# Routed experts of a decoder layer: the first product computed transposed, from blocks of the expert's matrix as stationary operand

## The edit

`hidden` swaps its operands. The stationary operand is now a 128 x 128 block of the expert's matrix (input channels c by hidden channels f), and the moving operand is xT, 128 tokens wide. The bank then holds the product transposed: hidden channels on the partitions, tokens along the row, one 128-column part for each of four f. The three matmuls for each c are made for each f as well: 48 matmuls with 128 columns in place of 12 with 512. Gelu is elementwise and its instruction keeps its shape; its output already has the layout of hT, so the transposes of it go, with their semaphore, and ScalarE and VectorE split hT from the gelu output in SBUF and not from a PSUM bank. `result` is unchanged.

```diff
@@ -1348,7 +1348,7 @@
         added = sem("added")
         xT_ready, xT_high, xT_low = sem("r_xT_ready"), sem("r_xT_high"), sem("r_xT_low")
         h_ready, gelu_done = sem("r_h_ready"), sem("gelu_done")
-        hT_ready, hT_high, hT_low = sem("hT_ready"), sem("hT_high"), sem("hT_low")
+        hT_high, hT_low = sem("hT_high"), sem("hT_low")
         y_ready, y_done = sem("r_y_ready"), sem("r_y_done")
         pool_waits = sem("r_pool_waits")
         Q = SLOT_TILES
@@ -1420,15 +1420,15 @@
                 def h_high(i, k):
                     i, k = i + k // 8, k % 8
                     q = i * 8 + k
-                    act.wait_ge(hT_ready, q + 1)
+                    act.wait_ge(gelu_done, q + 1)
                     wait(act, y_ready, q - 1)
-                    nc.scalar.activation(hT[k % 2][:, 0], bank[4 + k % 2][:].rearrange("p (c t) -> p c t", c=KT), ACT.Copy).then_inc(hT_high, 1)
+                    nc.scalar.activation(hT[k % 2][:, 0], h_sb[k % 2].rearrange("p (c t) -> p c t", c=KT), ACT.Copy).then_inc(hT_high, 1)
 
                 def gelu(i, k):
                     i, k = i + k // 8, k % 8
                     q = i * 8 + k
                     act.wait_ge(h_ready, q + 1)
-                    wait(act, hT_ready, q - 1)
+                    wait(act, hT_low, q - 1)
                     nc.scalar.activation(h_sb[k % 2], bank[2 + k % 2][:], ACT.Gelu, scale=1.0 / WSCALE).then_inc(gelu_done, 1)
 
                 x_high(0, 0)
@@ -1461,7 +1461,7 @@
                     i, k = i + k // 8, k % 8
                     q = i * 8 + k
                     dve.wait_ge(hT_high, q + 1)
-                    nc.vector.tensor_tensor(hT[k % 2][:, 1], bank[4 + k % 2][:].rearrange("p (c t) -> p c t", c=KT), hT[k % 2][:, 0],
+                    nc.vector.tensor_tensor(hT[k % 2][:, 1], h_sb[k % 2].rearrange("p (c t) -> p c t", c=KT), hT[k % 2][:, 0],
                                             ALU.subtract).then_inc(hT_low, 1)
 
                 def y_out(i, k):
@@ -1499,15 +1499,6 @@
                         last = nc.tensor.transpose(bank[k % 2][:, c * P:c * P + P], xg[k][:, c * P:c * P + P], ident[:])
                     last.then_inc(xT_ready, 1)
 
-                def h_transposes(i, k):
-                    i, k = i + k // 8, k % 8
-                    q = i * 8 + k
-                    pe.wait_ge(gelu_done, q + 1)
-                    wait(pe, hT_low, q - 1)
-                    for c in range(KT):
-                        last = nc.tensor.transpose(bank[4 + k % 2][:, c * P:c * P + P], h_sb[k % 2][:, c * P:c * P + P], ident[:])
-                    last.then_inc(hT_ready, 1)
-
                 def expert_of(q):
                     return pe.value_load(tile_expert[0:1, bass.ds(q, 1)], min_val=0, max_val=NE - 1)
 
@@ -1526,7 +1517,16 @@
                     e = expert_of(q)
                     wait(pe, gelu_done, q - 1)
                     pe.wait_ge(xT_low, q + 1)
-                    expert_product(e, bank[2 + k % 2], xT[k % 4], 0).then_inc(h_ready, 1)
+                    x = xT[k % 4]
+                    for f in range(KT):
+                        fs = slice(f * P, f * P + P)
+                        hT_out = bank[2 + k % 2][:, fs]
+                        for c in range(KT):
+                            w_high, w_low = (experts[:, bass.ds(e * 2, 1), h, c, fs].rearrange("p o n -> p (o n)") for h in range(2))
+                            nc.tensor.matmul(hT_out, w_high, x[:, 0, c], start=(c == 0), stop=False)
+                            nc.tensor.matmul(hT_out, w_high, x[:, 1, c], start=False, stop=False)
+                            last = nc.tensor.matmul(hT_out, w_low, x[:, 0, c], start=False, stop=(c == KT - 1))
+                    last.then_inc(h_ready, 1)
 
                 def result(i, k):
                     i, k = i + k // 8, k % 8
@@ -1543,15 +1543,12 @@
 
                 def ordered(i, k):
                     hidden(i, k)
-                    if not (isinstance(i, int) and i * 8 + k == 0):
-                        h_transposes(i, k - 1)
                     if not (isinstance(i, int) and i * 8 + k + 2 >= Q):
                         x_transposes(i, k + 2)
                     if not (isinstance(i, int) and i * 8 + k < 2):
                         result(i, k - 2)
                 turns_all(pe, ordered)
                 result(0, Q - 2)
-                h_transposes(0, Q - 1)
                 result(0, Q - 1)
```

## What the kernel has to compute

```python
s_sel = jnp.take_along_axis(s, topk_idx, axis=1)          # the two chosen experts' scores, then normed to gates
h = jax.nn.gelu(jnp.einsum('nd,edh->neh', xf, ew1), approximate=False)   # (512 -> 512) for each expert
y = jnp.einsum('neh,ehd->ned', h, ew2)                                   # (512 -> 512)
routed_out = jnp.einsum('ned,ne->nd', y, comb)
return (shared_out + routed_out).reshape(B, T, C)
```

## Baseline

| what | value |
|---|---|
| time, median of 3 runs | 2425.03 us |
| the profiled execution: its time is given as the span from first to last instruction | 2417.2 us |
| TensorE busy over the span | 2125.0 us (88%) |
| VectorE, ScalarE, GpSimd busy | 1381.6, 1012.5, 571.9 us |
| mean granted TensorE clock | 0.962 |
| L1518, L1519, L1520 (both expert products), 576 matmuls each | 218.9 us busy each, 380 ns a matmul |
| L1508 (transposes of gelu), 288 of them | 43.3 us busy, 273 ns each |

### Its profile

How to read it: one execution, slowest core, us unless ns; L and a number is a source line. 1 busy time by engine, 2 the same in 40 slices (tenths; PEclk the granted TensorE clock), 3 DMA queues, 4 the chain that set the end, 5 groups by cost and what they waited for, 6 DMA issues and landing times. The chain is left out here.

```text
span 2417.2 us, 48487 instructions
## 1 busy us (share of the span) xinstructions
PE 2125.0 (88%) x17162; PEld 1268.5 (52%) x17163; DVE 1381.6 (57%) x2926; ACT 1012.5 (42%) x2024; POOL 571.9 (24%) x500
## 2 busy tenths in 40 slices
PE   4789898899899798988887719999999989999997
PEld 2556566556566566566565404444444445555553
DVE  4788778788788787787785552233222133333332
ACT  3766666556565565566564222111111122222221
POOL 2421020020110200201102037665200124444443
PEclk9999999999999899999998759999999999999999
DMA  4010010200200200102002091333211145444443
GB/s 169 2 39 2 20 72 2 92 2 2 91 2 2 92 2 33 60 2 74 1 1 73 1 177 57 88 124 127 81 44 43 52 118 88 87 87 87 87 87 57
DMA packets 81510, 140.49 MB, mean 58 GB/s; under 512 B 29625, under 2 KB 29625, under 8 KB 79265
## 3 DMA queue, kind: packets, MB, share of 16 engines
q1 hardware_dynamic: 59600, 86.37, 11.5%
q0 software_dynamic: 21712, 51.46, 10.5%
HBM read 84.98 MB, written 52.83 MB: 57 GB/s over the span
## 5 line engine op out<-in xcount | busy, mean ns | idle before, releaser
L524 ACT ACTIVATE probs<-score_bank,neg_max 128x128 f32<-128x128 f32 (+3 forms) x512 | 269.9, 527 | 146.9 <-DVE neg_max L661 142.3
L461 ACT ACTIVATE probsT<-probsT_bank 128x128 f16<-128x128 f32 (+3 forms) x512 | 224.2, 438 | 153.0 <-PE probsT_bank L840 151.0
L667 DVE TENSOR_TENSOR probsT<-probsT_bank,probsT 128x128 f16<-128x128 f32 (+3 forms) x512 | 248.2, 485 | 45.3 <-ACT probsT L461 41.2
L661 DVE TENSOR_REDUCE neg_max<-score_bank 128x1 f32<-128x128 f32 (+3 forms) x512 | 243.4, 477 | 39.9 <-PE score_bank L833 35.1
L402 POOL TENSOR_SCALAR rstd<-moments 128x4 f32<-128x4 f32 x24 | 6.4, 268 | 985.9 <-DVE moments L562 985.5
L840 PE MATMUL probsT_bank<-ident,probs 128*128 128x128 f32 x1280 | 232.3, 280 | 5.8 <-ACT probs L524 5.7
L1274 PE MATMUL ffn_bank<-experts,w 128*128 128x512 f16 x512 | 195.0, 381 | 34.2 <-PEq L999 34.2
L1518 PE MATMUL ffn_bank<-experts,w 128*128 x576 | 218.9, 380 | 4.4 <-DVE w L1457 2.8
L1519 PE MATMUL ffn_bank<-experts,w 128*128 x576 | 218.9, 380 | 0.0
L1520 PE MATMUL ffn_bank<-experts,w 128*128 x576 | 218.9, 380 | 0.0
L831 PE MATMUL score_bank<-latents,left 128*128 128x128 f16 (+3 forms) x512 | 155.9, 305 | 49.9 <-ACT probs L524 33.1
(11 more groups left out here) (278 smaller groups left out, 5389.1 us busy)
## 6 DMA issues: line engine op xcount, KB each, us to landing
experts<-in_ew POOLq DMA_DIRECT2D x13, 1024.0 KB, 5.8
x_in<-in_x SPq DMA_DIRECT2D x8, 1024.0 KB, 5.6
x_res<-in_x SPq DMA_DIRECT2D x8, 1024.0 KB, 7.9
x<-x_res SPq DMA_DIRECT2D x8, 1024.0 KB, 4.3
xn<-xn SPq DMA_DIRECT2D x8, 1024.0 KB, 4.4
xn_transposed<-xT SPq DMA_DIRECT2D x8, 1024.0 KB, 4.3
experts<-xn_transposed SPq DMA_DIRECT2D x8, 1024.0 KB, 5.0
experts<-x SPq DMA_DIRECT2D x8, 1024.0 KB, 5.6
```

Of the source, the lines that this page charges most:

```text
L461: return nc.scalar.activation(out, in_, ACT.Copy, scale=scale)
L524: nc.scalar.activation(probs[:, k % TT, 0:n], score_bank[k % 2][:, 0:n], ACT.Exp, bias=neg_max[:, k % STEPS:k % STEPS + 1], scale=1.0).the ...
L661: nc.vector.tensor_reduce(neg_max[:, k % STEPS:k % STEPS + 1], score_bank[k % 2][:, 0:n], AX_X, ALU.max, negate=True).then_inc(max_done, 1)
L667: nc.vector.tensor_tensor(probsT[:, j % 4, 1, 0:n], probsT_bank[j % 2][:, 0:n], probsT[:, j % 4, 0, 0:n], ALU.subtract).then_inc(pT_low, 1)
```

## A guess before measuring

The prediction took TensorE to bound the routed stage: 31.7 us saved on transposes less 9.4 us for extra weight loads gives 22.3 us saved, hence 2403 us, with a range from 2390 to 2470 us.

## On the chip

The edit cost 3.1% of the run time.

| | time, median | against the kernel before |
|---|---|---|
| before | 2424.92 us (2424.28 to 2426.32, 4 runs) | |
| after | 2500.45 us (2495.70 to 2502.07, 4 runs) | ratio 1.0308 (95% interval 1.0295 to 1.0320) |

The account below looks back on a forecast made before the run.

Parts of the forecast that it names:

- The sum is 31.7 - 9.4 = 22.3 us saved, a turn of about 5.75 us: Routed stage, 72 turns: 31.7 us saved by dropping one transpose set, 9.4 us lost to 48 weight loads replacing 12.
- The rate that it used: First product: 0.057 us for each 128-column matmul with its own load, from three such matmuls taking 0.17 us in attention.
- The prediction's own caveat: First product: 48 matmuls in succession, register addresses and doubled instructions might slow TensorE, to about 2483 us; slower: 0.26.
- a guessed rate of 0.08 us a matmul: Caveat's first product: estimate between 0.057 and 0.11 us, making the product 3.84 us and the turn 0.81 us longer.
- TensorE sets the pace: Routed stage: TensorE busy for all of a 100 us stretch, VectorE, ScalarE and GpSimd each for less than half.
- The array's own sum: TensorE's turn: 6.06 us before, less 0.44 us of transposes, plus 0.13 us for the new product, about 5.75 us.
- GpSimd has room for such a turn: Output adds in the routed stage: they follow VectorE with 3.19 us idle, so a turn of about 5.75 us fits.

Follow-up runs that it names:

- run 30: No label: 30 counts adds in "In that run 30 of them"; that run is the kernel before without the transposes of gelu, 2416.36 us.
- The run meant to show it: The changed kernel with the expert's number loaded into a register once, ahead of the turns, for both products of all tiles: 2403.19 us, ratio 0.9918.

## Afterwards

### Why the prediction was wrong

The prediction was 2403 us, faster; the kernel takes 2500.45 us, slower by 75.5 us and outside the range of 2390 to 2470 us.

**The main cause.** Every block of a matrix chosen by the expert's number needs its address computed in a register by TensorE's own sequencer, from 0.124 us after the one before in the trace. The old first product used 8 blocks, 128 x 512 each, the new one 32 of 128 x 128. In a turn that makes 40 with the second product's 8, where there were 16. With the two loads of the number (0.84 us each) the sequencer's turn became about 7.0 us by an estimate from its records, longer than the 5.71 us that the array needs, and the measured turn went from 6.053 to 7.102 us. With the blocks at fixed addresses (which leaves out the choice of the expert in the first product), and all 48 weight loads and matmuls kept, the kernel took 2402.66 us (a turn of 5.713 us). With 24 computed addresses in place of 32 it took 2434.59 us: 0.105 us by the turns of the trace, 0.114 us by the times, for each of the 576 that went.

**The step that failed** is "The sum is 31.7 - 9.4 = 22.3 us saved, a turn of about 5.75 us". It added up what the array executes and put the work of TensorE's sequencer at nothing. The rate that it used came from the attention stage, where addresses are fixed and the row of matmuls is three long. The sequencer's work is what set the turn: 7.102 us in place of 5.75. The prediction's own caveat named the register addresses and priced them at 2483 us; it gave the slower outcome a chance of 0.26. That was the case that came true. Its price rested on a guessed rate of 0.08 us a matmul and was 17 us short. The real rate isn't one number: in the turn looked at, 27 matmuls at 0.056 us, for which the sequencer was ahead, the rest at 0.086, and then a wait before the second product, 0.3 us in most turns and up to 1.2, where the load of the next number is no longer hidden.

The Trainium skill's page "TensorE: Matmul & The Clock Gate", section "Back-to-back issue gap", gives about 81 ns a matmul of 128 columns in a sustained stream of loads and matmuls, against 56 ns isolated. By that figure the fixed-address kernel should have been slow as well; in it a stream of 48 pairs kept 0.056 us a matmul, so here the measurement decides for 56 ns, and the slower pace of the changed kernel has the register work as its cause.

**TensorE sets the pace: right before, wrong after.** In a stretch of 100 us within the turns (2100 to 2200 us) it was busy for all of it before, and for 95.12 us after. The waits put its idle time down to issue.

**The array's own sum: near.** A turn of about 5.75 us was forecast for the work of the array, and with the register work away it is 5.713 us. The 36 extra matmuls and loads were priced at 0.13 us a turn and cost 0.10 (5.713 us against 5.617 with only the transposes gone). Forecast were 22.3 us saved; the kernel with fixed addresses saves 20.2 us against the kernel before on the same chip. That these two are so close is in part luck: the shorter turn alone is worth 72 x 0.34 = 24.5 us, and 3.8 us are lost again behind the last transposes of gathered rows, for a reason that no run here shows.

**"GpSimd has room for such a turn": barely.** The 3.19 us that GpSimd stood idle before an add was read as room. It was for the most part the time in which the previous add had to land: adds held by nothing else came 5.75 us apart, in a turn of 6.05. With the first product as before and only the transposes of gelu left out the kernel took 2416.36 us, 6.5 us faster and not 31, because adds that come one after another need about 5.75 us each. In that run 30 of them took 1.91 us or more (up to 2.05) to issue in place of 1.58: they start just after VectorE has begun a subtraction with both inputs in SBUF. With one input of that subtraction taken from PSUM the kernel took 2401.74 us, and no add was slowed. In the changed kernel none of the 72 adds overlaps this subtraction and none is slowed, so this limit had no part in the 75.5 us.

The Trainium skill's page "SBUF — State Buffer", section "Who interferes with whom", says that a VectorE instruction with two SBUF inputs contends with a GpSimd instruction that reads SBUF. These two runs agree, if the issue of an add, whose row numbers lie in SBUF, counts as such: 1.91 us against 1.58 us.

**What stays open:** how much of the loss the two number loads carry by themselves. The run meant to show it removed the address computations too.

### What to carry to other kernels

Before tiles are cut smaller on an engine, count what its sequencer must do for each: a block of a matrix whose address depends on a loaded value costs register work in program order, here 0.124 us a block. Three matmuls of 128 columns take the array 0.168 us and used two such blocks, 0.248 us. Four times as many such blocks can turn a full array into a waiting one, though every matmul runs at full rate. And before a saving on the busiest engine is counted in full, look for the serial chain right behind it: two kernels here, with turns of 5.713 and 5.617 us on TensorE, both end at about 2402 us, and in both the dependent DMA adds come 5.75 us apart on average.

### What the runs showed that was not expected

- A register-computed address costs TensorE's sequencer 0.124 us from one to the next as a rule, with two or four instructions (loads and matmuls) between them. Its instruction itself is shown with 46 ns.
- Loading one number from SBUF into a register takes 0.30 us as a rule and up to 0.99 us in the changed kernel, and about 0.84 us or more with its checks until the next address is begun. In the kernel before, with the sequencer ahead of the array, the same two loads a turn cost the array nothing.
- A stationary load of 128 x 128 float16 for each 128 columns costs next to nothing where the addresses are fixed: 48 in a row at 0.056 us a matmul, 0.10 us a turn more than 12 loads with 512 columns each.
- Moving an operand of VectorE from PSUM to SBUF can slow GpSimd: 30 of 72 issues of an indirect DMA took 1.91 to 2.05 us in place of 1.58 us, each begun with the subtraction already running.
